# Product-key retrieval: one head's search per step beside the picks of a head searched two steps before, ordered by semaphores

### What is the reference?

```python
q = x @ w_q * (1.0 / np.sqrt(1.0 + BN_EPS))
queries = q.reshape(b, n, 2, HEADS, DIM_KEY).transpose(2, 0, 1, 3, 4)
sim = jnp.einsum('pbnhd,hkpd->pbnhk', queries, keys)
v0, i0 = jax.lax.top_k(sim[0], TOPK)
v1, i1 = jax.lax.top_k(sim[1], TOPK)
all_scores = v0[..., :, None] + i0[..., None, :].astype(v0.dtype)
all_scores = all_scores.reshape(*all_scores.shape[:-2], -1)
scores, pk_indices = jax.lax.top_k(all_scores, TOPK)
weights_down = jnp.take(weight_down_embed, pk_indices, axis=0)
weights_up = jnp.take(weight_up_embed, pk_indices, axis=0)
h = jnp.einsum('bnd,bnhkd->bnhk', q, weights_down)
h = jax.nn.gelu(h)
h = h * jax.nn.softmax(scores, axis=-1)
out = jnp.einsum('bnhk,bnhkd->bnd', h, weights_up)
```

### What does the change do?

The call for a pair becomes a step for one head: it searches head `n` and picks head `n - 2`, with the operations of the two in alternation. The drains go; each operation raises a semaphore of VectorE's own, and an operation that reads its result waits for it. ScalarE now negates the maximum. POOL builds sums by head. The filler matmuls before the last head, the diagonal of head 7 (ACT to VectorE) and of head 6 (VectorE to POOL), and the halves of the last products are rearranged.

```diff
-            def search(k):
-                tops, picks = [], []
...
-                for b, work, sim in tops:
-                    dve.max(topv[:, b, 0:8], sim)
-                for b, work, h in picks:
-                    dve.wait_ge(*at("peer_sum_ready", h + 1))
-                    dve.max(best[:, b, 0:8], peer_all[:, b, :])
-                settle()
...
+            def search_and_pick(h, p):
+                search, pick = h < H, p >= 0
+                b, w = h % 4, h % 2
+                if search:
+                    sim, work = ps[:, 1 + h // 2, w * KEYS:(w + 1) * KEYS], peer_work[:, w, :]
+                    dve.wait_ge(*at("peer_sim_ready", h // 2 + 1))
+                    dve.max(topv[:, b, 0:8], sim).then_inc(sig("peer_search_step"), 1)
+                q, work2 = p % 4, peer_work2[:, p % 2, :]
+                if pick:
+                    dve.wait_ge(*at("peer_sum_ready", p + 1))
+                    dve.max(best[:, q, 0:8], peer_all[:, q, :]).then_inc(sig("peer_pick_step"), 1)
+                if search:
+                    searched(h, 1)
+                    dve.match_replace(work, topv[:, b, 0:8], sim, NEG).then_inc(sig("peer_search_step"), 1)
+                if pick:
+                    picked(p, 1)
+                    dve.match_replace(work2, best[:, q, 0:8], peer_all[:, q, :], NEG).then_inc(sig("peer_pick_step"), 1)
+                    if p % 2 == 0 and p:
+                        weight_sums(p - 2, p)
+                    if p == H - 1:
+                        weight_sums(p - 1, p)
+                if search:
+                    dve.max_index(topi[:, b, 0:8], topv[:, b, 0:8], sim).then_inc(sig("peer_search_step"), 1)
+                    searched(h, 2)
+                    dve.max(topv[:, b, 8:16], work).then_inc(sig("peer_search_step"), 1)
+                if pick:
+                    picked(p, 2)
+                    dve.max(best[:, q, 8:16], work2).then_inc(sig("peer_pick_step"), 1)
+                if search:
+                    searched(h, 4)
+                    dve.max_index(topi[:, b, 8:16], topv[:, b, 8:16], work).then_inc(sig("peer_search_step"), 1)
+                if pick:
+                    picked(p, 3)
+                    dve.match_replace(peer_rest[:, q, :], best[:, q, 8:16], work2, NEG).then_inc(sig("peer_pick_step"), 1)
+                if search:
+                    searched(h, 5)
+                    dve.tensor_copy(topif[:, b, :], topi[:, b, :]).then_inc(sig("peer_search_step"), 1)
+                if pick:
+                    picked(p, 4)
+                    dve.wait_ge(*at("peer_exp_ready", p + 1))
...
+                    dve.scalar_tensor_tensor(peer_pick[:, q, :], peer_rest[:, q, :], NEG, peer_exp[:, q, :], ALU.is_equal,
+                                             ALU.mult, accum_out=picksum[:, p:p + 1]).then_inc(sig("peer_pick_step"), 1)
...
+            for n in range(H + PICK_LAG):
+                search_and_pick(n, n - PICK_LAG)
+            weight_sums(H - 1, H)
+            dve.wait_ge(*at("peer_inv_ready", H // 2 + 1))
+            dve.wait_ge(*at("peer_head_added", H - 2))
+            dve.tensor_scalar(x1_t[:, 1, :], ident[:], pickinv[:, H - 1:H], None, ALU.mult) \
+                .then_inc(sig("peer_diag_ready1"), 1)
             dve.wait_ge(*at("peer_gelu_ready", 1))
             for m in range(2):
-                last = dve.tensor_tensor(z_t[:, m, :], ps[:, 6 + m, 0:P], x1_t[:, 2 + m, :], ALU.mult)
-            last.then_inc(sig("peer_weights_ready"), 1)
+                dve.wait_ge(*at("peer_head_added", H + m))
+                dve.tensor_tensor(z_t[:, m, :], ps[:, 6 + m, 0:P], x1_t[:, 2 + m, :], ALU.mult) \
+                    .then_inc(sig("peer_weights_ready"), 1)
...
+            for h in range(H):
+                act.wait_ge(*at("peer_pick_step", PICK_STEPS * h + 1))
+                nc.scalar.mul(negbest[:, h % 4:h % 4 + 1], best[:, h % 4, 0:1], -1.0).then_inc(sig("peer_negbest_ready"), 1)
...
+            for h in range(H):
+                if h >= 4 and h % 2 == 0:
+                    diagonal((h - 4) // 2)
+                head_sums(h)
+            diagonal(2)
+            diagonal(3)
...
                 if h == H - 2:
                     pe.wait_ge(*at("gate_m_ready", 1))
                     residual_first((0, 1), 3)
-                pe.wait_ge(*at("peer_masked", h + 1))
+                if h == H - 1:
+                    keep_clock(5, times=8)
+                pe.wait_ge(*at("peer_pick_step", PICK_STEPS * (h + 1)))
...
-            pe.wait_ge(*at("peer_weights_ready", 1))
-            residual_project((0, 1), z_t, peer_up, 2)
+            for m in range(2):
+                pe.wait_ge(*at("peer_weights_ready", m + 1))
+                for half in range(2):
+                    last = pe.matmul(ps[:, half, 0:D // 2], z_t[:, m, :], peer_up[:, m, half * D // 2:(half + 1) * D // 2],
+                                     start=False, stop=(m == 1))
+                    if m:
+                        last.then_inc(sig("residual_summed"), 1)
```

More of the change, by code:

```diff
@@ L44 @@
 PICKS = TOPK * TOPK
+SEARCH_STEPS = 6
+PICK_STEPS = 5
+PICK_LAG = 2
 E = 8
@@ L585, in _, with head_sums @@
             layer_norm_rstd(3)
[L586 to L595, removed]
+            def head_sums(h):
+                pool.wait_ge(*at("peer_search_step", SEARCH_STEPS * (h + 1)))
+                if h:
+                    pool.wait_ge(*at("peer_sum_ready", h))
+                pool.tensor_tensor(peer_all[:, h % 4, :].rearrange("p (i j) -> p i j", i=TOPK),
+                                   topv[:, h % 4, :].unsqueeze(2).broadcast_to([P, TOPK, TOPK]),
+                                   topif[:, h % 4, :].unsqueeze(1).broadcast_to([P, TOPK, TOPK]), ALU.add) \
+                    .then_inc(sig("peer_sum_ready"), 1)
             def diagonal(k):
@@ L761, in diagonal @@
                 nc.scalar.mul(x1_t[:, 1, :], ident[:], pickinv[:, 2 * k + 1:2 * k + 2]).then_inc(sig("peer_diag_ready1"), 1)
[L763 to L768, removed]
+            for h in range(H):
+                act.wait_ge(*at("peer_pick_step", PICK_STEPS * h + 1))
+                nc.scalar.mul(negbest[:, h % 4:h % 4 + 1], best[:, h % 4, 0:1], -1.0).then_inc(sig("peer_negbest_ready"), 1)
+                act.wait_ge(*at("peer_negbest_ready", h + 1))
+                nc.scalar.activation(peer_exp[:, h % 4, :], peer_all[:, h % 4, :], ACT.Exp,
+                                     bias=negbest[:, h % 4:h % 4 + 1]).then_inc(sig("peer_exp_ready"), 1)
+                if h >= 2 and h % 2 == 0:
+                    diagonal(h // 2 - 1)
+                if h == 3:
                     act.wait_ge(*at("gate_folded", 1))
                     nc.scalar.copy(ctxv[0:E, :], ps[0:E, 0, :]).then_inc(sig("gate_fold_ready"), 1)
-                if k:
-                    diagonal(k - 1)
-                if k == 2:
+                if h == 5:
                     act.wait_ge(*at("gate_fold_transposed", 1))
@@ L776, in _ @@
                         .then_inc(sig("gate_m_ready"), 1)
-            diagonal(H // 2 - 1)
             layer_norm_t(4)
@@ L1249, in _ @@
                     weights("gate_wk")
-                    pe.wait_ge(*at("peer_exp_ready", 4))
+                    pe.wait_ge(*at("peer_exp_ready", 2))
                     for c in range(CH):
@@ L1272, in _ @@
                                      start=(h == 0), stop=(h == H - 1))
-                last.then_inc(sig("peer_head_added"), 1)
-            pe.wait_ge(*at("peer_weights_ready", 1))
-            residual_project((0, 1), z_t, peer_up, 2)
+                    if m or h == H - 1:
+                        last.then_inc(sig("peer_head_added"), 1)
+            for m in range(2):
[5 more added lines that the diff above has]
+                        last.then_inc(sig("residual_summed"), 1)
             keep_clock(7, times=7)
@@ L1981, in _, with searched, picked @@
-            dve.wait_ge(*at("peer_head_added", H))
+            def searched(h, n):
+                dve.wait_ge(*at("peer_search_step", SEARCH_STEPS * h + n))
+            def picked(h, n):
+                dve.wait_ge(*at("peer_pick_step", PICK_STEPS * h + n))
+            def search_and_pick(h, p):
[38 more added lines that the diff above has]
+                    dve.wait_ge(*at("peer_exp_ready", p + 1))
+                    if p >= 4:
+                        dve.wait_ge(*at("peer_head_added", p - 3))
+                    dve.scalar_tensor_tensor(peer_pick[:, q, :], peer_rest[:, q, :], NEG, peer_exp[:, q, :], ALU.is_equal,
+                                             ALU.mult, accum_out=picksum[:, p:p + 1]).then_inc(sig("peer_pick_step"), 1)
@@ new lines, in weight_sums @@
+            def weight_sums(first, end):
+                dve.wait_ge(*at("peer_pick_step", PICK_STEPS * end))
+                dve.reciprocal(pickinv[:, first:end], picksum[:, first:end]).then_inc(sig("peer_inv_ready"), 1)
+            for n in range(H + PICK_LAG):
[5 more added lines that the diff above has]
```

(1 more changed line is left out.)

### Where does the old version spend its time?

How to read it: one execution, slowest core, us unless ns; L and a number is a source line. 1 busy time by engine, 2 the same in 40 slices (tenths; PEclk the granted TensorE clock), 3 DMA queues, 4 the chain that set the end, 5 groups by cost and what they waited for, 6 DMA issues and landing times.

```text
span 467.8 us, 7857 instructions
## 1 busy us (share of the span) xinstructions
PE 429.8 (92%) x2897; PEld 333.3 (71%) x2897; DVE 234.8 (50%) x676; ACT 136.0 (29%) x396; POOL 41.6 (9%) x75
## 2 busy tenths in 40 slices
PE   7999999990668989999999999999999999999996
PEld 6698746980167779797977979776878898385392
DVE  6644465459982261656576665757641551111112
ACT  2312324122110201354453544534112233122121
POOL 3000010001220010010101101021120000000000
PEclk9999999996679999999999999999999999999999
DMA  8999599921002202657696975636600099999900
GB/s 306 388 423 349 239 384 403 378 85 54 1 1 90 91 1 90 266 186 278 240 382 229 353 248 247 223 114 222 255 1 0 2 379 423 420 421 419 424 32 22
DMA packets 17761, 106.06 MB, mean 227 GB/s; under 512 B 3219, under 2 KB 5139, under 8 KB 6851
## 3 DMA queue, kind: packets, MB, share of 16 engines
q1 hardware_dynamic: 17442, 105.65, 58.1%
q10 hardware_dynamic: 288, 0.02, 0.0%
HBM read 105.40 MB, written 0.26 MB: 226 GB/s over the span
## 4 chain that ended last, share of the span: by engine, by line
PE 75%; DVE 12%; issue 6%; POOL 3%; ACT 3%; DVEq 1%; POOLq 0%
PE ps L952 12%; PE ps L940 10%; PE ps L1323 6%; PE ps L1332 6%; PE ps L1512 6%; PE ps L1364 6%; PE ps L928 3%; PE ps L963 2%; PE ps L982 2%; PE ps L1380 2%; PE ps L972 2%; PE ps L1096 2%; PE ps L1385 2%; PE ps L996 1%; PE ps L936 1%
## 5 line engine op out<-in xcount | busy, mean ns | idle before, releaser
L928 PE MATMUL ps<-ident 128*128 128x128 f32 x372 | 49.7, 290 | 2.7 <-POOL ident L555 2.7
L928 PEld LDWEIGHTS ps<-ident 128*128 128x128 f32 x372 | 47.4, 204 | 4.7 <-POOL ident L555 2.7
L952 PEld LDWEIGHTS ps<-y_t,ew 128*128 128x128 f32 x352 | 39.9, 192 | 1.7 <-issue 1.7
L952 PE MATMUL ps<-y_t,ew 128*128 128x128 f32 x352 | 40.2, 275 | 0.0
L940 PE MATMUL ps<-ew,y_t 128*128 128x512 f32 x72 | 33.0, 596 | 0.0
L1332 PE MATMUL ps<-y_t,ew 128*128 128x128 f32 x256 | 32.5, 277 | 0.0
L1323 PE MATMUL ps<-y_t,ew 128*128 128x128 f32 x256 | 31.9, 278 | 0.5 <-ACT y_t L659 0.5
L1323 PEld LDWEIGHTS ps<-y_t,ew 128*128 128x128 f32 x256 | 30.2, 192 | 2.2 <-issue 1.0
L1332 PEld LDWEIGHTS ps<-y_t,ew 128*128 128x128 f32 x256 | 30.1, 192 | 1.0 <-issue 1.0
L1364 PE MATMUL ps<-ew,ctx_t 128*128 128x256 f32 x128 | 29.1, 380 | 0.0
L669 ACT ACTIVATE prob_store<-ps,nmax_s 128x128 f32<-128x128 f32 x72 | 25.3, 384 | 12.5 <-DVE nmax_s L1699 12.5
(11 more groups left out here) (449 smaller groups left out, 750.7 us busy)
## 6 DMA issues: line engine op xcount, KB each, us to landing
ew<-in_l_w SPq DMA_DIRECT2D x20, 1024.0 KB, 21.6
ew<-in_l_wqk SPq DMA_DIRECT2D x8, 2048.0 KB, 7.9
dense<-in_l_w SPq DMA_DIRECT2D x12, 1024.0 KB, 21.1
erows<-in_l_rows SPq DMA_DIRECT2D x8, 1280.0 KB, 9.3
ew<-in_l_wv SPq DMA_DIRECT2D x8, 1024.0 KB, 6.9
ew<-in_l_wo SPq DMA_DIRECT2D x8, 1024.0 KB, 6.6
ew<-in_gqa_wq SPq DMA_DIRECT2D x3, 1024.0 KB, 9.9
ew<-in_gqa_wk SPq DMA_DIRECT2D x3, 1024.0 KB, 15.5
```

The costliest lines, as they stand in the source:

```text
L928: pe.matmul(ps[:, b, 3 * P:4 * P], ident[:], ident[:], start=True, stop=True)
L952: last = pe.matmul(ps[:, b, m * n:(m + 1) * n], w[:, c, (first + m) * P:(first + m + 1) * P], in_t[:, c, 0:n], start=(c == 0), stop=(c == ...
```

### How fast was the old version?

| what | value |
|---|---|
| time, median of 3 runs | 469.52 us (468.16 to 469.57) |
| time of the profiled execution | 469.56 us |
| span of the profiled execution | 467.8 us |
| DVE busy over the whole span | 234.8 us (50%) |
| PE busy over the whole span | 429.8 us (92%) |
| share of DVE in the chain that ended last | 12% |
| DVE MAX8, lines 1931, 1934, 1950, 1952, between 103 and 142 us | 3.0, 3.2, 3.0, 3.0 us, 8 each |
| DVE waits between 103 and 142 us, all | 2.4 us (before the stage), 0.4 us (POOL sums), 0.4 us (PE) |

### What happened to the run time?

About level: a run takes 0.38% less time than it did.

The changed kernel took 467.58 us (median of 10 runs, 466.31 to 468.21), the kernel before 469.19 (10 runs, 468.16 to 471.36): ratio 0.9962, 95% interval 0.9945 to 0.9978, so 1.6 us faster by the medians. The profiled execution took 467.83 us with a span of 464.6, 3.2 us less span than before (467.8). Of its time 3.2 us lie outside the span, 1.8 before, so the time fell less than the span; why is not shown. In its runs beside the experiments the kernel before had spans of 466.4 to 466.5 us in some and 467.1 to 468.0 in the others, and its one trace is of the longer kind, so up to 1.3 us of a difference to that trace need not be the change's.

A forecast was written before the change was run, and what follows sets the result against it. The retrieval was taken as bound by VectorE until the last mask. The last matmul 2.0 us earlier plus about 0.3 from the halved product, kept by later layers, gave 2.3 us: 467.2 us, range 465.2 to 468.9.

The forecast's parts named there:

- The retrieval on VectorE: From 103.8 us to the last mask at 139.5: six full steps and four partial ones make 33.2, ending 2.5 us earlier.
- A step: In the retrieval on VectorE: one head takes 3.9 us instead of 4.3, so six full steps take 23.4.
- the four steps that only search or only pick: At the retrieval's ends: two of search at about 2.4 us and two of picks at about 2.5, exposed to own latency.
- The mask beside POOL's sum: In each VectorE step: POOL's sum of one head should start too late to stretch the mask, 0.83 us beside sums before.
- The last matmul of the heads: On TensorE behind the last mask, ending at 143.3 us before: only 2.0 us earlier, as fillers precede head 7.
- the fillers would outlast the last pick: TensorE ahead of head 7: sixteen filler matmuls at 0.13 to 0.25 us take 2.1 to 4.1 us, may outlast it.
- The halved product: Behind the last head's matmuls: about 0.3 us more gain.
- the later layers would keep the gain: The layers behind the retrieval follow in a chain and should keep the 2.3 us.
- The feared case: Low clock at fillers and projection: fillers 4.1 us, projection 2 us more, about 471 us; slower given 0.07.

### Why the prediction came out, and where its steps were off

The main cause of the gain is that the drains went. With the operations and their order as before, and only semaphores in place of the drains, the kernel took 465.91 us against 469.47. With forty drains added to the changed kernel, its semaphores kept, it took 474.34 against 467.32. On VectorE the drains account for 3.26 of the 3.65 us by which the last mask came earlier. The order by single heads, with what moved along with it (the negations to ScalarE, POOL's sums by head), gave the other 0.4; its parts were not run one by one. Behind the last mask the rest of the change cost more than that: the first projection matmul started 35.56 us after the first maximum of the retrieval, and 34.85 with the semaphores alone.

The forecast of 467.2 us met 467.58, with a gain of 2.3 us forecast and 1.6 measured (469.19 to 467.58), but three of its terms were off, in opposite directions. That they nearly cancelled is luck: up to the projection the kernel gained 4.2 to 4.6 us in the two traces of the change, about twice the forecast, and a later stage gave 1.5 back.

**The retrieval on VectorE, forecast 2.5 us shorter, was 3.65 shorter** (35.73 to 32.08 us from the first maximum to the end of the last mask). The mechanism was right. A step was sized at 3.9 us and took 3.78 (22.7 over six), and the four steps that only search or only pick were sized at 9.8 together and took 9.4. What was underrated was the drains. Two steps of 3.9 are 0.83 us less than the old call for a pair of heads (8.63); the mask that POOL's sums stretched is 0.41 of that, which leaves 0.4 for the drains and the rest. Semaphores in place of the drains alone took 0.67 off the call (8.63 to 7.96), with negations, cast and reciprocal still in it. The Trainium skill, page "VectorE: DVE Perf Modes", section "The DRAIN you can't avoid", says that a semaphore after an operation costs nothing extra and that an operation which isn't held starts before the pipe has emptied behind the one ahead. The traces agree with both: a maximum of 0.43 us is followed by the next after 0.33 us without semaphores and after 0.34 with semaphores raised and awaited, and only the explicit drain adds 0.15 us.

**The mask beside POOL's sum** behaved as forecast: its mean fell from 575 to 425 ns, worth 1.2 us over eight heads; six full steps took 22.7 us, where three pair calls with semaphores, at 7.96, make 23.9. It didn't add to the gain in full, since single heads pay 0.2 us of it back at the beginning and 0.6 at the end, where steps without a partner expose their own latency (2.3 to 2.4 us a step against 3.78 for a full one with twice the work). So pairs and single heads differ by 0.4 us only. The Trainium skill, page "GPSIMD Engine Reference", section "Specifications", names SBUF interfaces that GpSimd shares with VectorE, with contention for VectorE instructions that have two SBUF inputs; the mask has two, and it is the operation whose mean fell when POOL's sum started behind it.

**The last matmul of the heads, forecast 2.0 us earlier, came 4.3 earlier** (143.34 to 139.00). The last mask came 3.8 of these earlier. From its end to the last matmul the forecast let TensorE lose 0.5 us to the fillers, at either level of the clock, and it gained 0.6 (3.82 to 3.25). Less of the heads' work was left there: heads 2 and 3, which ran at 135.95 before, ran ten microseconds earlier, in this line of the changed kernel's timeline:

```profile
125.92 1.13 PE L1276 MATMUL ps<-x_t,prob_store 128*128 128x128 f32 x8 [0.45 <-POOL x_t L603]
```

The fillers ran at a granted clock of 1.00 (2.4 GHz), the sixteen in 1.95 us. From heads 2 and 3 to the last matmul the mean clock was 0.59 before (135.9 to 143.4 us), from heads 4 and 5 on 0.76 in the changed kernel (132.9 to 139.0). In its second trace the fillers took 1.95 us again, and the part behind the last mask was 0.4 us longer. That the fillers would outlast the last pick was right: head 7's diagonal was there at 136.3 us and its matmuls began at 138.4. Without the fillers, and with the router's clock held in both kernels, the time was 464.0 us against 465.7, so they cost 1.7 us, and they were not needed for the clock here: the projection behind took 1.99 us without them and 1.99 to 2.00 with them. The halved product brought 0.36 us between the last head's matmul and the projection (0.59 to 0.23), close to the 0.3 of the forecast.

**That the later layers would keep the gain was wrong.** The router of a later layer, 29 matmuls of the same shapes, ran at a mean granted clock of 0.65 (part of it at 1.2 GHz) instead of 1.00 (2.4 GHz) and took 4.92 us instead of 3.41. That gave back 1.5 us. With matmuls in two idle holes of TensorE ahead of it, 0.50 and 0.46 us long, the stage took 3.41 us and the kernel 465.7 us instead of 467.32 (the kernel before took 469.44 and 469.47 beside them). The holes alone don't lower the clock: the kernel before and the changed one without its fillers have the same holes and ran the router at 1.00. What decides between the levels stays open: pairs with semaphores entered the stage at 363.4 us and had the clock low there, the changed kernel without its fillers entered at 363.7 and had it at 1.00. The Trainium skill, page "TensorE: Matmul & The Clock Gate", section "What's actually happening", describes the activity window behind the clock gate as free-running, so that the transition depends on where the work lands in it. That fits the same work at either level; yet both traces of the changed kernel had it low, and no run here moved this stage alone in time.

The feared case, a low clock at the fillers and the projection with about 471 us, didn't come about: the projection took 2.0 us in every trace, and the fillers 1.95 us in both traces of the changed kernel.

These stages make up the whole difference between the traces. In the second trace of the changed kernel the retrieval began 0.56 us later than in the trace before, was 4.18 us shorter to the first projection matmul, and the router took 1.51 longer. That makes −2.11, and the spans differ by 2.1 (467.8 to 465.7).

### What carries over to other kernels?

Where short dependent operations of one engine alternate between two independent chains, own semaphores with another operation between producer and reader cost nothing that these traces show, and each explicit drain cost 0.15 to 0.16 us here; that, far more than the grouping into pairs or single heads, was the gain. Change one thing at a time: semaphores alone were worth more than the whole change, which lost 1.7 us to fillers put ahead of work that was nearly ready. After a gain, compare a later stage's granted clock between the traces, since the same instructions at the lower level can give part of it back (1.5 of 4.7 us here).

### What did the runs show that was not expected?

- The same 29 matmuls of the router took 3.41 to 3.42 us in four traces and 4.87 to 4.92 in four others, with the same code from the retrieval's end on in all but two of the first four, where the holes ahead of the router were filled.
- With semaphores in place of the drains TensorE's part behind the last mask was also shorter, 2.38 us instead of 4.41: from the matmuls of heads 2 and 3 to the last head the granted clock was 0.59 before and 1.00 with semaphores alone, with the same matmuls. There is one trace of each, so it is not shown that this follows from the drains each time.
- The untouched layers ahead of the retrieval end up to 1.3 us apart from trace to trace (first maximum at 103.67 to 104.98 us).
